# Second attention: the sum of exponentials moves from ScalarE's accumulators to one VectorE reduction per quarter

### Which function is being tuned?

```python
q = (Q @ wQ_w.T + wQ_b).reshape(N, -1, H, DK).transpose(0, 2, 1, 3)
k = (K @ wK_w.T + wK_b).reshape(N, -1, H, DK).transpose(0, 2, 1, 3)
v = (V @ wV_w.T + wV_b).reshape(N, -1, H, DV).transpose(0, 2, 1, 3)
scores = jnp.einsum('bhqd,bhkd->bhqk', q, k) * scale
scores = jnp.where(attnMask[:, None, :, :], jnp.float32(-10000.0), scores)
attns = jax.nn.softmax(scores, axis=-1)          # the sums are taken here
out = jnp.einsum('bhqk,bhkd->bhqd', attns, v)
```

### What was edited?

ScalarE's four exponentials of a quarter no longer write sums. `invert` on VectorE first adds up the exponentials of the quarter in one reduction (128 x 4x128 to 128 x 4), waits for it by a new semaphore, and then takes the reciprocal.

```diff
+        totalled = sem("f_totalled")
...
                     for j in range(HQ):
                         ins = a.activation(expd[:, q, j, :], s_ps[:, q % 2, j, :], ACT.Exp,
-                                           bias=negmax[:, q, j:j + 1], accum_out=total[:, q, j:j + 1])
+                                           bias=negmax[:, q, j:j + 1])
                     ins.then_inc(exped, 1)
...
                     v.wait_ge(exped, n * NQ + (q + 1))
                     if n > 0:
                         v.wait_ge(probed, (n - 1) * NQ + (q + 1))
+                    v.tensor_reduce(total[:, q, :], expd[:, q, :, :], AX.X, ALU.add).then_inc(totalled, 1)
+                    v.wait_ge(totalled, n * NQ + (q + 1))
                     v.reciprocal(rtotal[:, q, :], total[:, q, :]).then_inc(inverted, 1)
```

### Where does the old version spend its time?

One profiled execution on the slowest core, in us unless ns is written; L12 is line 12 of the kernel. 1 busy time (PEld: TensorE's weight loads), 2 busy tenths in 40 slices (PEclk: granted clock), 3 DMA queues, 4 the chain that ended last, 5 costly groups with the idle time before them and its releaser, 6 DMA issues. The chain is left out here.

```text
span 879.8 us, 16080 instructions
## 1 busy us (share of the span) xinstructions
PE 705.5 (80%) x5197; PEld 544.5 (62%) x5197; DVE 554.2 (63%) x1129; ACT 508.5 (58%) x1152; POOL 324.4 (37%) x323
## 2 busy tenths in 40 slices
PE   4467666669965999996998998979889746999991
PEld 2245444458753888874777777767777633676661
DVE  7689999975826878877754656735736652333332
ACT  3677788348861888863545676646656512444440
POOL 4555565750203222203303334354453541333331
PEclk9756888669996999997995999979999876999996
DMA  3785445113995323204000005011110001111105
GB/s 114 159 215 121 82 87 110 20 50 101 225 197 151 72 72 72 48 1 131 0 1 5 9 4 199 6 43 43 42 44 4 17 26 38 42 41 42 42 27 143
DMA packets 121510, 62.63 MB, mean 71 GB/s; under 512 B 65874, under 2 KB 109781, under 8 KB 121312
## 3 DMA queue, kind: packets, MB, share of 16 engines
q1 hardware_dynamic: 117056, 56.44, 28.0%
q0 software_dynamic: 2272, 4.27, 1.4%
q10 hardware_dynamic: 2112, 1.05, 0.4%
HBM read 41.15 MB, written 19.99 MB: 69 GB/s over the span
## 5 line engine op out<-in xcount | busy, mean ns | idle before, releaser
L1013 DVE TENSOR_TENSOR b_in_lo<-b_inner,b_in_hi 128x512 fp32r<-128x512 f32 x128 | 98.7, 804 | 40.3 <-ACT b_in_hi L954 40.1
L966 ACT ACTIVATE b_inner<-b_up,b_b_now 128x512 f32<-128x512 f32 x128 | 87.5, 687 | 51.3 <-PE b_up L718 49.8
L1544 POOL TENSOR_TENSOR f_prob<-f_expd,f_rtotal 128x512 f32<-128x512 f32 x64 | 66.5, 1040 | 130.8 <-DVE f_rtotal L1900 125.0
L1888 DVE COPY_PREDICATED_SCALAR f_s<-f_mask,f_fill 128x512 f32 x64 | 48.0, 750 | 77.6 <-issue 77.5
L606 POOL TENSOR_TENSOR a_prob<-a_expd,a_rtotal 128x1024 f32<-128x1024 f32 x32 | 75.7, 2364 | 53.1 <-DVE a_rtotal L520 50.6
L1788 ACT ACTIVATE f_expd<-f_s,f_negmax 128x128 f32<-128x128 f32 x256 | 90.2, 370 | 5.0 <-DVE f_negmax L1893 4.3
L1596 PE MATMUL f_s<-kT,qT 64*128 64x128 f32 x512 | 79.2, 300 | 5.5 <-ACT f_expd L1788 5.2
L2053 DVE TENSOR_TENSOR f_expd<-f_expd,f_t 128x512 f32<-128x512 f32 x39 | 26.8, 688 | 84.2 <-PE f_t L1742 84.2
L954 ACT ACTIVATE b_in_hi<-b_inner 128x512 fp32r<-128x512 f32 x128 | 79.8, 632 | 0.0
L1596 PEld LDWEIGHTS f_s<-kT,qT 64*128 64x128 f32 x512 | 66.4, 201 | 17.3 <-issue 9.5
L1570 POOL DMA_INDIRECT expert_rows<-f_prob,f_val x39 | 38.3, 982 | 97.6 <-DVE f_prob L2060 97.6
(11 more groups left out here) (249 smaller groups left out, 1735.4 us busy)
## 6 DMA issues: line engine op xcount, KB each, us to landing
sorted_rows<-b_empty SPq DMA_DIRECT2D x1, 8514.0 KB, 55.5
b_gate_rows<-gate_rows SPq DMA_DIRECT2D x8, 1024.0 KB, 8.8
kn<-k_parts SPq DMA_DIRECT2D x16, 288.0 KB
qn<-q_parts SPq DMA_DIRECT2D x16, 288.0 KB
b_w<-in_W_dram SPq DMA_DIRECT2D x14, 256.0 KB, 8.9
f_val<-sorted_rows SPq DMA_DIRECT2D x39, 66.0 KB, 1.8
kT<-in_Wg_dram SPq DMA_DIRECT2D x1, 2048.0 KB, 9.4
qT<-in_Wu_dram SPq DMA_DIRECT2D x1, 2048.0 KB, 9.4
```

The lines of the kernel that those rows point to most:

```text
L966: a.activation(inner[:, k % 2, c, :], up_ps[:, c, :], ACT.Gelu, bias=b1_now[:, b, c:c + 1]).then_inc(innered, 1)
L1013: v.tensor_tensor(in_lo[:, k % 2, c, :], inner[:, k % 2, c, :], in_hi[:, k % 2, c, :].bitcast(F32), ALU.subtract).then_inc(in_lo_done, 1)
L1544: g.tensor_tensor(prob[:, q % 2, :, :], expd[:, q, :, :], rtotal[:, q, :].unsqueeze(2).broadcast_to([P, HQ, T]), ALU.mult).then_inc(probed, 1)
L1888: v.copy_predicated(s_ps[:, q % 2, :, :], mask[:, b, :].unsqueeze(1).broadcast_to([P, HQ, T]), fill[:].unsqueeze(2).broadcast_to([P, HQ, T ...
```

### How fast was the old version?

| | |
|---|---|
| median of three runs | 881.92 us (881.9 to 886.29) |
| the profiled execution | 881.57 us, span 879.8 us |
| busy over the span | PE 80%, DVE 63%, ACT 58%, POOL 37% |
| exponentials of the second attention | first at 463.8 us, last at 697.8 us |
| 600 to 640 us | PE 36.18, DVE 27.19, ACT 25.81, POOL 18.30 us busy of 40 |
| 640 to 680 us | PE 34.56, DVE 21.90, ACT 23.98, POOL 19.30 us busy of 40 |

### What was expected?

The prediction took TensorE's waits in the second attention to bound the kernel. Delayed turnings less what the scores get back, some 12 - 3 = 9 us slower, gave 890 us, with a range of 881 to 899 us.

### Did it help?

The kernel now needs 2.9% more time.

The changed kernel took 906.35 us (median of four runs, 903.79 to 909.02), and the kernel before, beside it, 881.91 us. The ratio is 1.0288, with a 95% interval of 1.0204 to 1.0372: 2.9% slower. (It is the ratio of the means of the runs; the medians alone give 1.0277.)

What follows compares the result with a forecast made beforehand.

Steps and rivals of the forecast that it cites:

- TensorE sets the pace, and its waits count: Second attention: TensorE busy some 35 of every 40 us; it waits 12.8 us for multiplied exponentials, 5.2 us for exponentials.
- Each such turning comes 0.8 us later: Turnings that wait for the product: a 0.69 us reduction before the reciprocal plus about 0.1 us for the new wait.
- The delay costs about 0.8 us in each of 14 to 16 batches: Second attention: 21 waits would give 17 us; neighbouring waits partly share a delay, so some 12 us were taken.
- At the lower clock TensorE comes later than the product, so those stretches are spared: Lower-clock stretches of the second attention: TensorE arrives after the product, one reason for counting only 14 to 16 batches.
- The earlier exponentials give back up to 2.8 us: Scores' 7 waits for exponentials: without accumulator reads a quarter's exponentials end about 0.4 us earlier, at most 2.8 us.

### Why was the prediction wrong?

The prediction was 890 us with a range of 881 to 899 us; the kernel took 906.35 us. The direction was right, and so was the path: the reduction delays GpSimd's product, and the product delays TensorE. The sum was not: a loss of 8 us was forecast and 24 us came. The step that failed is the price of that delay. It was taken as one delay of 0.8 us in nearly every batch, and a change of TensorE's clock was put at nothing.

In what follows, a quarter is four of a batch's 16 heads, the product is GpSimd's multiplication of a quarter's exponentials, the turning is TensorE's transposition of the product, and an undisturbed batch is one without routing work, at the full clock.

**Main cause.** The reduction takes 0.68 us and stands on VectorE, with a gap of 0.03 us, between the maximum of one quarter and the reciprocal of the quarter before, which GpSimd's product and then TensorE's turning wait for. With the same reduction placed behind the reciprocal and ScalarE's sums kept, the kernel took 886.58 us (ratio 1.0008 to the kernel before); ahead of it, with ScalarE's sums kept as well, 911.23 us (ratio 1.0288, with an interval of 1.0181 to 1.0395; the change itself has 1.0288 too).

**"TensorE sets the pace, and its waits count."** Right, but not the whole: its clock counts too. VectorE got 42 us more work in the stage (the second attention), and with the reduction off the product's path such a load cost between nothing and 0.4%.

**"Each such turning comes 0.8 us later."** Right to a tenth: 0.7 us. At one such place the wait went from 0.41 to 1.13 us, in an undisturbed batch from 0.36 to 1.09 us.

**"The delay costs about 0.8 us in each of 14 to 16 batches."** Wrong twice, and the two errors nearly cancel, which is luck. The count was taken from the waits for the product in the trace before, on the view that two neighbouring waits share one delay. At full clock a batch became 1.4 us longer (12.9 to 14.3 us), twice 0.71 us. The second place had no wait before: the product of quarter 0 ended 0.16 us before TensorE came to it, and 0.7 us used that up. A list of waits doesn't show a path that is 0.16 us short of being one. A reduction over 8 of the 128 keys fits that factor: 0.21 us ahead of the reciprocal made the batch 0.4 us longer. But only five of 15 whole batches ran at the full clock in both traces. They grew by 7.3 us together; the other ten grew by 15.8 us, about as much as their lower clock accounts for. Apart from the clock the 15 batches so paid some 7.5 us by this estimate, and TensorE's idle time in the whole stage grew by 9.6 us, where the forecast had 12 us less what the scores get back, 9 us.

**"At the lower clock TensorE comes later than the product, so those stretches are spared."** Only half of the truth, and the larger part of the miss. Where TensorE was slow the delay was indeed hidden, but the changed kernel also spent more time at the lower clock: 84.3 us of the stage in place of 44.3 us. At that level (1.2 in place of 2.4 GHz) eight matmuls of the scores take 2.07 us in place of 1.16 us. In the two traces the 28.2 us of the stage are 9.6 us more idle time and 18.6 us more busy time for the same 1598 matmuls. Over all executions on record (25 before, 4 after) the span grew by 20 us, of which up to 9 us are the clock's, by the mean granted clock of each (0.863 to 0.883 before, 0.862 to 0.873 after). So the clock took somewhat under half of the loss on average, and two thirds in the profiled pair. The Trainium skill, "TensorE: Matmul & The Clock Gate", section "What's actually happening", puts it as "the default state is throttled, and activity releases the throttle"; the traces before and after agree in direction, as the stage with more idle time has the lower clock. The other traces don't bear it out by idle time alone: the kernel without any sums had the least idle time in the stage, 23.0 us, and 64.1 us at the lower clock. Why the clock fell more often is not shown.

**"The earlier exponentials give back up to 2.8 us."** The waits did shrink so, from 5.2 to 2.3 us, but no time came back. A quarter's exponentials ended 0.37 us sooner (1.14 in place of 1.51 us), and the scores' wait of 0.42 us went away, but the turning right behind is held by the product, which did not move. Without the accumulators and without a reduction the undisturbed batch stayed at 12.9 us; with the reduction it was 14.3 us with and without accumulators.

**Still open.** The kernel without accumulators and without a reduction was 1.1% slower than the kernel before (893.71 us), with 64.1 us at the lower clock in place of 44.3. It is not an accident of one execution: its four had a mean granted clock of 0.860 to 0.865, where the kernel before has 0.863 to 0.883 and 0.873 on average. Whether faster exponentials shift TensorE's waits so that its clock falls more often, or the constant sums do something, was not told apart. With the reduction in place, taking the accumulators away made no difference in time that the runs can show (both ratios 1.0288, each uncertain by about 1%), so it isn't needed to explain the loss.

### What carries over to other kernels?

Before work is moved onto an engine with room to spare, look at where in its program it lands: what stands right behind it, and who waits for that. Here the same 0.68 us cost nothing measurable behind the reciprocal and 2.9% ahead of it. When a delay is priced from a trace, count every place where the delayed result is used, and compare the delay with the slack at each, not only with the waits that the trace lists; in a pipeline that repeats per quarter and per batch, a place with 0.16 us of slack is nearly as good as a wait. Leave room in the range for TensorE's clock: here it took about half of the loss, and no wait in the trace before told that it would. And a saving on a wait is worth nothing if the next step of the same engine is held by another path.

### What did the runs show of the hardware?

- ScalarE's exponentials of 128x128 with an accumulator start every 0.34 us in the kernel before, and without every 0.26 us in the changed one ((1.14 - 0.37) / 3), though the accumulator read is listed with 211 ns: more than half of it overlaps.
- VectorE's sum over 128x512 took 676 ns in the changed kernel, and over 128x32, with 8 keys of each head, 0.18 us; the reciprocal that waits for it by a semaphore on its own engine starts 0.03 us after its end in both.
- The lower clock came in stretches of a few to some 20 us in each trace. In the stage before the change all six began during or within 3 us after a wait of TensorE of 1.2 to 2.8 us, yet waits of 1.5 us at 574 and 638 us were followed by none. At one and the same place a wait of 2.77 us was followed by some 4 us of the lower clock in the kernel before, and one of 2.97 us by some 18 us in the kernel without sums.
